# A turned probability plane widened to 32 bits by a GpSimd transfer instead of a VectorE instruction

## The diff under test

The widening of the turned low plane leaves VectorE. GpSimd issues a transfer that copies `turned[1]` (128x1664, 16 bits) to `pT[1]` (128x1664, 32 bits), after its scaling of the slot's probabilities and ahead of its low halves; it first waits until `attend` has read the buffer, and until the plane is turned. [...] The transfer adds 16 to its semaphore when it has landed, hence the counts of 16.

```diff
@@ sync_heads
             if g > 0:
-                sp.wait_ge(pT_lo_ready, g)
+                sp.wait_ge(pT_lo_ready, 16 * g)
             sp.wait_ge(half_lo_ready, g * TT + TT)
             turn(1, turned_lo_landed)
@@ gpsimd_heads
+        def cast_lo(heads):
+            if heads >= BEHIND:
+                pool.wait_ge(ring_filled, USE["z", heads - BEHIND] + 1)
+            pool.wait_ge(turned_lo_landed, 16 * heads)
+            pool.dma_start(pT[1][:, :, :], turned[1][:, :, :]).then_inc(pT_lo_ready, 16)
+
         def slot(g):
...
             if g > 0:
-                pool.wait_ge(turned_lo_landed, 16 * g)
+                cast_lo(g)
...
         for g in range(HEADS):
             slot(g)
+        cast_lo(HEADS)
@@ scalar_heads
-            act.activation(pT[0][:, :, :], turned[0][:, :, :], ACT.Copy,
-                           scale=1.0 / PROB_SCALE).then_inc(pT_hi_ready, 1)
+            act.copy(pT[0][:, :, :], turned[0][:, :, :]).then_inc(pT_hi_ready, 1)
...
-                    hi(("z", g - BEHIND), zT[0][:, :])
+                    hi(("z", g - BEHIND), zT[0][:, :], 1.0 / PROB_SCALE)
@@ vector_heads
-        def pT_lo(heads):
-            dve.wait_ge(turned_lo_landed, 16 * heads)
-            dve.tensor_scalar(pT[1][:, :, :], turned[1][:, :, :], 1.0 / PROB_SCALE, None,
-                              ALU.mult).then_inc(pT_lo_ready, 1)
-
...
-                lo(("z", g - BEHIND), [t[:, :] for t in zT])
+                lo(("z", g - BEHIND), [t[:, :] for t in zT], 1.0 / PROB_SCALE)
...
-            if g > 0:
-                pT_lo(g)
@@ tensor_heads, attend
-            pe.wait_ge(pT_lo_ready, g + 1)
+            pe.wait_ge(pT_lo_ready, 16 * g + 16)
@@ vector_mlp, first_batch
-            tail.pT_lo(HEADS)
```

More of the change, by code:

```diff
@@ L574, in z_hi @@
         def z_hi(g):
-            hi(("z", g), zT[0][:, :])
+            hi(("z", g), zT[0][:, :], 1.0 / PROB_SCALE)
         tail = Names()
@@ L782, in z_lo @@
         def z_lo(g):
-            lo(("z", g), [t[:, :] for t in zT])
+            lo(("z", g), [t[:, :] for t in zT], 1.0 / PROB_SCALE)
         tail = Names()
-        tail.z_lo, tail.pT_lo, tail.gate_up_lo = z_lo, pT_lo, gate_up_lo
+        tail.z_lo, tail.gate_up_lo = z_lo, gate_up_lo
         return tail
```

## The program it belongs to

```python
x = L0_attn_resid_pre                      # (8, 512, 256)
h = _layernorm(x, axis=-1) * (1 + ca) + sa
q = (h @ Wq.T).reshape(b, s, H, DH)        # the same for k and v
scores = jnp.einsum('bqhd,bkhd->bhqk', q, k) / math.sqrt(DH)
scores = jnp.clip(scores, -1024.0, 1024.0) + alibi_causal_mask
attn = jax.nn.softmax(scores, axis=-1)
z = jnp.einsum('bhqk,bkhd->bqhd', attn, v)
x = x + ga * jnp.einsum('bqhd,ohd->bqo', z, Wo.reshape(d, H, DH))
...                                        # then a gated MLP that keeps 2 of 4 hidden values
```

## Where the time went without the edit

| what | value |
|---|---|
| median of three runs | 1575.84 us |
| the profiled execution: its time, its span | 1574.19 us, 1572.1 us |
| busy share of the span | PE 97%, DVE 84%, ACT 72%, POOL 62% |
| stretch 90 to 1270 us (attention slots): PE busy, DVE busy, POOL busy | 1176.63, 1013.82, 792.27 us |
| the same stretch: granted TensorE clock, DMA share | 1.00, 0.55 |
| chain that ended last, share by engine | PE 84%, DVE 7%, ACT 5%, POOL 1%, DMA 1% |
| the widening on DVE (L711), 128 instructions | 179.4 us, mean 1401 ns |

### Profiler output for the unedited kernel

One profiled execution on the slowest core, in us unless ns is written; L12 is line 12 of the kernel. 1 busy time (PEld: TensorE's weight loads), 2 busy tenths in 40 slices (PEclk: granted clock), 3 DMA queues, 4 the chain that ended last, 5 costly groups with the idle time before them and its releaser, 6 DMA issues.

```text
span 1572.1 us, 25673 instructions
## 1 busy us (share of the span) xinstructions
PE 1529.8 (97%) x8368; PEld 1333.8 (85%) x8368; DVE 1313.6 (84%) x2815; ACT 1131.6 (72%) x2517; POOL 973.5 (62%) x1216
## 2 busy tenths in 40 slices
PE   6899999999999999999999999999999989999996
PEld 5788888888888888888888888888888868888885
DVE  6788888888888888888888888888888866888876
ACT  5677787778777877787777778777878865555552
POOL 5566766776676667666766676667667743544453
PEclk9999999999999999999999999999999999999998
DMA  8454565555554655464646545554657530111100
GB/s 283 82 80 87 88 123 90 90 88 114 89 98 89 117 95 88 88 115 88 96 85 123 95 88 112 90 91 90 133 95 135 102 113 27 41 54 41 41 14 27
DMA packets 458613, 144.81 MB, mean 92 GB/s; under 512 B 435440, under 2 KB 449776, under 8 KB 458480
## 3 DMA queue, kind: packets, MB, share of 16 engines
q1 hardware_dynamic: 458480, 143.18, 46.6%
HBM read 25.70 MB, written 8.39 MB: 22 GB/s over the span
## 4 chain that ended last, share of the span: by engine, by line
PE 84%; DVE 7%; ACT 5%; issue 2%; POOL 1%; DMA 1%; SPq 0%; DVEq 0%; ACTq 0%
PE ring L814 44%; PE ring L888 14%; PE out_ps L902 10%; PE ring L1412 10%; PE out_ps L1424 5%; ACT probs L528 1%; DVE probs L724 1%; ACT half_hi L493 1%; PE ring L1373 1%; POOL half_lo L426 1%; DVE beats L1270 1%; DVE probs L730 1%; ACT zT_hi L475 0%; DVE kT_lo L697 0%; DVE pT_lo L711 0%
## 5 line engine op out<-in xcount | busy, mean ns | idle before, releaser
L426 POOL TENSOR_TENSOR half_lo<-probs,half_hi 128x512 f16<-128x512 f32 (+3 forms) x512 | 498.7, 1005 | 15.5 <-DMA turned_lo<-half_lo 11.5
L420 POOL TENSOR_SCALAR probs<-probs,row_inv 128x512 f32<-128x512 f32 (+3 forms) x512 | 266.6, 541 | 389.7 <-DVE row_inv L733 389.7
L528 ACT ACTIVATE probs<-probs,neg_max 128x512 f32<-128x512 f32 (+3 forms) x512 | 284.7, 556 | 272.2 <-DVE neg_max L730 271.7
L730 DVE CUSTOM_DVE_ANT_0 probs<-probs,key_rel 128x512 f32<-128x512 f32 (+3 forms) x512 | 268.5, 543 | 55.9 <-DVE probs L724 1.2
L724 DVE TENSOR_SCALAR probs<-ring 128x512 f32<-128x512 f32 (+1 forms) x384 | 227.2, 592 | 2.9 <-PE ring L814 1.5
L493 ACT CAST half_hi<-probs 128x512 f16<-128x512 f32 (+3 forms) x512 | 207.6, 457 | 3.5 <-DMA turned_hi<-half_hi 2.6
L499 ACT ACTIVATE pT_hi<-turned_hi 128x1664 fp32r<-128x1664 f16 x128 | 204.3, 1596 | 0.0
L1084 POOL TENSOR_TENSOR kept_lo<-hid,kept_hi 128x512 fp32r<-128x512 f32 x64 | 104.3, 1656 | 148.4 <-ACT kept_hi L1148 148.4
L711 DVE TENSOR_SCALAR pT_lo<-turned_lo 128x1664 fp32r<-128x1664 f16 x128 | 179.4, 1401 | 0.7 <-DMA turned_lo<-half_lo 0.4
L814 PE MATMUL ring<-kT_hi,qT_hi 128*128 128x512 f32 (+3 forms) x512 | 168.5, 329 | 6.5 <-DVE kT_lo L697 6.3
L814 PE MATMUL ring<-kT_lo,qT_hi 128*128 128x512 f32 (+3 forms) x512 | 166.1, 324 | 0.0
(11 more groups left out here) (158 smaller groups left out, 4074.8 us busy)
## 6 DMA issues: line engine op xcount, KB each, us to landing
xin<-x SPq DMA_DIRECT2D x8, 512.0 KB, 4.8
out<-y_out SPq DMA_DIRECT2D x8, 512.0 KB, 2.9
attn_T<-out_T SPq DMA_DIRECT2D x7, 512.0 KB, 3.9
x<-x SPq DMA_DIRECT2D x7, 512.0 KB, 3.9
attn_in<-attn_T SPq DMA_DIRECT2D x7, 512.0 KB, 4.8
wq_raw<-wqT SPq DMA_DIRECT2D x4, 512.0 KB, 9.6
wk_raw<-wkT SPq DMA_DIRECT2D x4, 512.0 KB, 10.2
wv_raw<-wvT SPq DMA_DIRECT2D x4, 512.0 KB, 10.8
```

Source lines behind the costliest of these rows:

```text
L420: pool.tensor_scalar(blk, blk, row_inv[:, n:n + 1], PROB_SCALE, ALU.mult, ALU.mult).then_inc(probs_ready, 1)
L426: pool.tensor_tensor(half[1][:, cols], probs[:, AREA[i]:AREA[i] + WIDTH[i]], half[0][:, cols], ALU.subtract).then_inc(half_lo_ready, 1)
L528: act.activation(blk, blk, ACT.Exp, bias=neg_max[:, i:i + 1], scale=-1.0, accum_out=row_sum[:, n:n + 1]).then_inc(exp_done, 1)
L730: dve.tensor_tensor_reduce(blk, blk, key_rel[:, S - WIDTH[i]:S], -SLOPE[h], 3e38, ALU.add, ALU.min, neg_max[:, i:i + 1]).then_inc(max_read ...
```

## A guess before measuring

The prediction took TensorE to set the pace before and the single-buffer loop of turn and cast after: 11.1 us against 9.37, 1.7 us more in some 125 slots, 215 us less a few, gives 1785 us; 8 in 10 between 1640 and 1960.

## Timing with the edit

The kernel now needs 3.9% more time.

| | before | after |
|---|---|---|
| median | 1574.62 us (1572.71 to 1576.22) | 1635.33 us (1632.28 to 1636.94) |
| profiled execution: time, span | 1574.19, 1572.1 us | 1632.28, 1630.2 us |

The ratio is 1.0387 (95% interval 1.0367 to 1.0406): the change costs 61 us, 3.9%. In the kernel changed the factor 2^-15 of the 16-bit planes is taken out where `z` is copied from PSUM; that the widening of the high plane on ScalarE no longer scales changed little (1581 ns in the mean, 1596 before).

What follows compares the result with a forecast made beforehand.

Steps and rivals of the forecast that it cites:

- TensorE sets the pace, so the 1.36 us freed on VectorE are mostly off the path: Attention slots: TensorE is busy 1176.63 of 1180 us, so VectorE's 1.36 us a slot count only at eight sequence boundaries.
- The cast lands 4.8 to 8 us after its issue, 6.4 in the middle: GpSimd's 832 KB cast, issue to landing: a 512 KB load's 4.8 us as it is, or in proportion to bytes.
- The loop of turn, cast and next turn needs 11.1 us: Single-buffer loop on the low plane: turn 4.3, cast 6.4, two hand-overs 0.4 us, against a slot of 9.37.
- GpSimd issues after its scaling, with 3.5 us of room before `attend`; half of the excess stays as a longer period: Second path, scaling to `attend`: a 6.4 us cast exceeds the room by 2.9 us; about half stays, period 10.8 us.
- The issue delays GpSimd's low halves: On GpSimd, in each slot: issuing the cast also delays its 3.86 us of low halves; no size given for the delay.
- The boundaries of the sequences give back 9 us: Eight sequence boundaries, where TensorE waits for VectorE's chain: about 8 x 1.1 = 9 us can come back.
- A cast that lands in under 3.5 us would leave TensorE no wait and make the kernel faster, 1567 us: Strongest opposite case: an on-chip cast lands within the room and the boundaries give back 9 us; faster had chance 0.05.
- The forecast of some 210 us more: Whole kernel: 1.7 us more in each of some 125 slots, 215 us, less a few at the boundaries, giving 1785 us.
- the low case: Cast landing in 4.8 us: the loop nearly fits, the second path gives some 10 us a slot, 1655 us.

## Looking back

### Why the prediction had the direction right and the size wrong

The main cause: TensorE, busy for 1176.63 of 1180 us in the attention slots before, now waits 53.3 us ahead of the product of probabilities and values (`attend`) for the cast to land, against 0.2 us before. The cast lands 3.7 us after GpSimd issues it; VectorE had widened the plane in 1.4 us. With the cast cut to a thirteenth, landing in 1.9 us, the wait is 5.4 us and the kernel takes 1595 us instead of 1635; with the bytes put back in a second transfer behind the short cast, to device memory, for which neither TensorE nor SyncE waits, it takes 1607 us.

The 61 us divide like this, each step from a run of its own: 26 us (1.7%) at least for the landing of 3.7 instead of 1.9 us; 14 us (0.9%) for the bytes together with the second transfer's issue of 0.6 us, so for the bytes at most; 10 us (0.6%) for GpSimd's wait until TensorE has read the old operand, behind which stand both the cast and GpSimd's low halves (the low 16-bit planes of the probabilities); and 11 us that remain in the kernel where the short cast goes to a tile that nobody reads and waits for nothing but its turn (the transposing transfer of the plane), which took 1584 us. By the trace these 11 us lie in the first 16 and the last 15 heads, where VectorE also makes low pieces of weights and takes longer for them; what lengthens those was not tried.

Step by step:

- *TensorE sets the pace, so the 1.36 us freed on VectorE are mostly off the path.* Right. VectorE went from 84% to 72% busy, and with the short cast, where VectorE is freed as well, more than half of the slots stay at 9.37 us and go no lower.
- *The cast lands 4.8 to 8 us after its issue, 6.4 in the middle.* Wrong, and this is the term that failed. It measured 3.7 us, below the lower bound. The estimate scaled a 512 KB load from device memory; a transfer within the core's own memory was the wrong thing to scale it from. Two sizes now give its form: 64 KB in 1.9 us and 832 KB in 3.7 us, so as an estimate about 1.7 us fixed and 2.3 ns a KB. The Trainium skill, "DMA: Bandwidth & Descriptors", section "Anatomy of one DMA — SWDGE (gpsimd) path", has a fit of 2.0 us plus bytes over 436 GB/s for a transfer issued by GpSimd: 3.95 us here as an estimate, a quarter of a microsecond above the trace and far nearer than the estimate from the load.
- *The loop of turn, cast and next turn needs 11.1 us.* Wrong by that term: 4.3 + 3.7 + 0.4 is 8.4 us, less than the slot of 9.37, and with a median turn this loop does not bind by itself.
- *GpSimd issues after its scaling, with 3.5 us of room before `attend`; half of the excess stays as a longer period.* The place was right: with 3.7 us the room is just overrun, and slots alternate, a stalled one giving the next some room. But 0.2 us of excess, halved, over some 125 slots would be 12 us, so with the right landing this sum would have come out far too low. What it left out is the spread of the turns: every low-plane turn of 4.6 us or more (37 before, 52 after, of 122) had an instruction fetch among its packets. Before, in a slot where the turn landed 5.4 us after its issue, 0.8 us of slack were still left between VectorE's widening and `attend`; with the cast such a turn reaches TensorE. `attend` starts late by 55.7 us over 116 heads: 39 in the 64 heads with a fetch, 17 in the others.
- *The issue delays GpSimd's low halves.* The issue takes 0.6 us, but the low halves themselves got faster, 823 ns in the mean instead of 1005; VectorE no longer widens beside them. The delay that did cost was the wait for TensorE.
- *The boundaries of the sequences give back 9 us.* They did not: the two slots there take 10.39 us in the mean, 10.19 before. By the trace VectorE lost there what it was relieved of: its low piece of the next sequence's `h` took 1.9 to 3.6 us at each of the eight boundaries, against 0.8 to 1.8 before, 10.9 us more in all. Whether this is what kept TensorE waiting there was not tried. The rows of before and after (minimum, median and longest of nine, in ns, the first of them at the kernel's start):

```profile
L706 DVE TENSOR_TENSOR hT_lo<-h_full,hT_hi x9: 681/956/1812, 14.8 to 1251.2; 128x512 fp32r<-128x512 f32 x9
```

```profile
L714 DVE TENSOR_TENSOR hT_lo<-h_full,hT_hi x9: 681/2134/3576, 15.4 to 1304.5; 128x512 fp32r<-128x512 f32 x9
```

- *A cast that lands in under 3.5 us would leave TensorE no wait and make the kernel faster, 1567 us.* The landing missed that by 0.2 us, but the condition is not enough: with the short cast, landing in 1.9 us, the kernel was still 1.3% slower than before.
- The forecast of some 210 us more was three and a half times the measured 61, and the low end of the range, 1640 us, stood 5 us above the time, because even the low case began at 4.8 us for the landing. That this low case's slot of 10.0 us is nearly the measured one (10.02) is luck: the one rests on too long a landing, the other on a shorter landing with late turns and waits that the sum left out.

### What to carry to other kernels

Before work is moved from an engine to a transfer, compare the time from issue to landing with the slack of its consumer, not the bytes with the bandwidth: here the engine being relieved was not the bottleneck, and 3.7 us replaced 1.4 us in a chain of single buffers with 0.8 us of slack in a slot with a late turn. Size a transfer by one with the same endpoints; a load from device memory, taken as it is or in proportion to bytes, gave 4.8 to 8 us for an on-chip transfer of 3.7. And judge the slack at the slow end of the other steps: the median turn nearly fitted, the turn with an instruction fetch did not.

### What the runs showed of the hardware

- An instruction fetch of 16 KB on the transfer engines holds up a transposing transfer beside it: from the issue of the high plane's turn to the landing of the low plane's it took 6.42 us with a fetch (of 16 or 8 KB) and 5.86 without in the kernel before, and the longest packet of the turns 1.3 us in the median beside a fetch of 16 KB, at most 0.21 without a fetch. The part of an 832 KB cast that lay beside the same pair, 72 of its 144 packets in the mean, cost 0.1 us (5.97 against 5.84).
- VectorE's widening of 128x1664 elements from 16 to 32 bits and GpSimd's element-wise instructions shut each other out. In the kernel before, the widening mostly started 0.7 us behind GpSimd's first low half (1.2 us long), took 1.4 us and ended 0.9 us after that half; the next one, 128x384, then took 1645 ns in the mean, and 925 in the kernel without the widening. The Trainium skill, "SBUF — State Buffer", section "Who interferes with whom", has the rule: where a VectorE instruction uses the pair of ports that the two engines share, whichever starts first holds it while the other blocks. The traces agree.
- With a transfer issued by GpSimd just ahead of its low halves, VectorE got in only behind three or four of these back-to-back instructions (the four took 3.05 us in one slot) in 114 of 116 heads, and the widening took 3.4 us in the mean. The same start behind the first low half, 0.2 to 0.4 us, gave 1.66 to 1.82 us without the transfer and 3.07 to 3.67 us with it. The kernel before with only such a transfer added, to device memory and waited for by neither TensorE nor SyncE, took 1795 us, 220 more and over three times what the whole change cost; why the transfer keeps VectorE out is not shown.
